# Queries and keys read already transposed, and a result written by one VectorE operation

### What is the reference?

```python
def _L0_cond_ref(query, key, value, braak_embed, braak_stages):
    bias = braak_embed[braak_stages][..., None]
    q = query + bias
    attn = jnp.einsum('bsd,btd->bst', q, key)
    attn = jax.nn.softmax(attn, axis=-1)
    return jnp.einsum('bst,btd->bsd', attn, value)
x = x + _L0_cond_ref(x, f, f, braak_embed, itok_B_0_5)
```

### Which lines change?

The host passes two more arrays, x and f re-laid so that each tile of queries or keys comes as 128 partitions of 512 with the contraction on the partitions. These are loaded per tile; the transposes of keys and queries are gone, and the splits read SBUF where they read PSUM. The bias is now spread along the free axis: the rows of bias go through DRAM and are read back broadcast to all partitions, one transfer per batch. VectorE computes the result from PSUM in one operation, and each tile is stored by itself. The scores get four PSUM banks, the transposed probabilities two. Nine matmuls on zeros run ahead of the first product, and the order of the terms in a product is turned round.

The diff, cut to its core: of the lines that are taken out, which stand in the kernel above, only some are shown.

```diff
-LEAD_K = 5
-LEAD_Q = 2
+LEAD_K_HI, LEAD_K_LO = 6, 5
+LEAD_BIAS, LEAD_Q_HI, LEAD_Q_LO = 4, 3, 2
+LEAD_V_HI, LEAD_V_LO = 2, 1
+LAG_SUM, LAG_PT, LAG_O, LAG_STORE = 1, 2, 3, 4
+LOAD_K, LOAD_Q, LOAD_V, LOAD_X = 8, 6, 5, 2
 UNROLL = 8
 FIRST = 11
+FIRST_Q = 2
...
-    x_sb = sb("x_sb", [P, 2 * C, D])
-    xb_sb = sb("xb_sb", [P, 2, R, P])
-    kb_sb = sb("kb_sb", [P, 2, R, P])
+    q_sb = sb("q_sb", [P, 8, C, P])
+    k_sb = sb("k_sb", [P, 8, S])
+    v_sb = sb("v_sb", [P, 8, D])
+    x_sb = sb("x_sb", [P, 8, D])
...
-    p_sb = sb("p_sb", [P, 2, S])
+    p_sb = sb("p_sb", [P, 4, S])
...
+    bias = sb("bias", [P, 2, C, P])
...
-    ps_s = [nc.alloc_psum_tensor(f"ps_s{n}", [P, S], F32) for n in range(2)]
+    idle_sb = sb("idle_sb", [P, S])
+    ps_s = [nc.alloc_psum_tensor(f"ps_s{n}", [P, S], F32) for n in range(4)]
     ps_o = [nc.alloc_psum_tensor(f"ps_o{n}", [P, D], F32) for n in range(2)]
-    ps_pT = nc.alloc_psum_tensor("ps_pT", [P, C, P], F32)
-    ps_q = nc.alloc_psum_tensor("ps_q", [P, C, P], F32)
-    ps_k = [nc.alloc_psum_tensor(f"ps_k{n}", [P, S], F32) for n in range(2)]
...
+            def load_queries(m, c):
+                if exists(m, c):
+                    sp.dma_start(q_sb[:, c % 8, :, :], x_t[2 * m + c // C, c % C, :, :, :]
+                                 ).then_inc(q_loaded[c % 8], 16)
+            def load_keys(m, c):
+                if exists(m, c):
+                    sp.dma_start(k_sb[:, c % 8, :], f_t[2 * m + c // C, c % C, :, :]).then_inc(k_loaded[c % 8], 16)
+            def load_values(m, c):
+                if exists(m, c):
+                    sp.dma_start(v_sb[:, c % 8, :], f[2 * m + c // C, P * (c % C):P * (c % C) + P, :]
+                                 ).then_inc(v_loaded[c % 8], 16)
+            def load_residual(m, c):
+                if exists(m, c):
+                    sp.dma_start(x_sb[:, c % 8, :], x[2 * m + c // C, P * (c % C):P * (c % C) + P, :]
+                                 ).then_inc(x_loaded[c % 8], 16)
+            def load_bias(m, b):
+                if exists(m, C * b):
+                    sp.dma_start(bias[:, b % 2, :, :],
+                                 scratch[bass.ds(2 * m + b, 1), :].broadcast_to([P, S])
+                                 ).then_inc(bias_loaded[b % 2], 16)
             def move_probabilities(m, c):
+                if exists(m, c):
+                    for a in QUADRANTS:
+                        sp.dma_start(pb_sb[Q * a:Q * a + Q, c % 4, :, :], p_sb[:, c % 4, P * a:P * a + P]
+                                     ).then_inc(moved[c % 4], 16)
+            def store(m, c):
+                if exists(m, c):
+                    sp.dma_start(out[2 * m + c // C, P * (c % C):P * (c % C) + P, :], o_sb[:, c % 4, :]
+                                 ).then_inc(stored[c % 4], 16)
             def step(m, c):
+                q_lo_before, v_lo_before = count(m, c + LOAD_Q - 7), count(m, c + LOAD_V - 7)
+                k_lo_before, q_before = count(m, c + LOAD_K - 7), count(m, c - c % C + C - FIRST_Q)
+                out_now = count(m, c - LAG_STORE + 1)
+                pT_before, exp_now = count(m, c - 3), count(m, c + 1)
+                if exists(m, c + LOAD_Q):
+                    reach(qlo_done, q_lo_before)
+                if exists(m, c + LOAD_V):
+                    reach(vlo_done, v_lo_before)
+                if exists(m, c + LOAD_K):
+                    reach(klo_done, k_lo_before)
+                if exists(m, c - LAG_STORE):
+                    reach(out_done, out_now)
+                if c % C == 1 and exists(m, c - 1 + 2 * C):
+                    reach(q_ready, q_before)
+                if exists(m, c):
+                    reach(pT_done, pT_before)
+                    reach(exp_done, exp_now)
+                move_probabilities(m, c)
+                store(m, c - LAG_STORE)
+                load_queries(m, c + LOAD_Q)
+                load_values(m, c + LOAD_V)
+                load_keys(m, c + LOAD_K)
+                load_residual(m, c + LOAD_X)
+                if c % C == 1:
+                    load_bias(m, c // C + 2)
...
             load_values(0, 0)
             load_values(0, 1)
+            load_keys(0, 4)
+            load_keys(0, 5)
+            load_queries(0, 3)
+            load_values(0, 2)
+            sp.wait_ge(rows_ready, 1)
+            sp.dma_start(scratch, rows_sb[:, :]).then_inc(rows_stored, 16)
+            load_values(0, 3)
+            sp.wait_ge(exp_done, 1)
+            move_probabilities(0, 0)
+            load_keys(0, 6)
+            load_queries(0, 4)
+            load_keys(0, 7)
+            load_values(0, 4)
+            load_queries(0, 5)
+            sp.wait_ge(rows_stored, 16)
+            sp.wait_ge(exp_done, 2)
+            move_probabilities(0, 1)
+            load_bias(0, 1)
+            load_residual(0, 0)
+            load_residual(0, 1)
+            sp.wait_ge(klo_done, 2)
+            sp.wait_ge(q_ready, C - FIRST_Q)
+            for c in range(2):
+                load_queries(0, c + LOAD_Q)
+                load_values(0, c + LOAD_V)
+                load_keys(0, c + LOAD_K)
+                load_residual(0, c + LOAD_X)
+            load_bias(0, 2)
...
+            def add_bias(m, c):
+                if not exists(m, c):
+                    return
+                if c % C == 0 or (isinstance(m, int) and UNROLL * m + c == FIRST_Q):
+                    wait(pool, bias_loaded[c // C % 2], m, 16, 16 * (c // 8 + 1))
+                wait(pool, q_loaded[c % 8], m, 16, 16 * (c // 8 + 1))
+                rows = bias[:, c // C % 2, c % C, :].rearrange("p (n s) -> p n s", n=1).broadcast_to([P, C, P])
+                pool.tensor_tensor(q_sb[:, c % 8, :, :], q_sb[:, c % 8, :, :], rows, ALU.add).then_inc(q_ready, 1)
+            def low_values(m, c):
+                if not exists(m, c):
+                    return
+                half, n = c // C % 2, c % C
                 wait(pool, vhi_done, m, 8, c + 1)
+                pool.tensor_tensor(v_lo[:, half, n, :], v_sb[:, c % 8, :], v_hi[:, half, n, :].bitcast(F32),
                                    ALU.subtract).then_inc(vlo_done, 1)
...
             def step(m, c):
+                add_bias(m, c + LEAD_BIAS)
+                low_values(m, c + LEAD_V_LO)
...
+                if not exists(m, c):
+                    return
+                if isinstance(m, int) and UNROLL * m + c < FIRST_Q:
+                    wait(act, first_q_ready, 0, 0, c + 1)
+                else:
+                    wait(act, q_ready, m, 8, c + 1 - FIRST_Q)
                 wait(act, scores_done, m, 8, c - 3)
-                act.activation(qT_hi[:, c % 4, :, :], ps_q[:, :, :], ACT.Copy).then_inc(qhi_done, 1)
+                act.activation(q_hi[:, c % 4, :, :], q_sb[:, c % 8, :, :], ACT.Copy).then_inc(qhi_done, 1)
             def high_keys(m, c):
+                if not exists(m, c):
+                    return
+                b, n = c // C, c % C
+                wait(act, k_loaded[c % 8], m, 16, 16 * (c // 8 + 1))
+                if n == 0:
                     wait(act, scores_done, m, 8, 4 * (b - 1))
-                act.activation(kT_hi[:, b % 2, j, :], ps_k[c % 2][:, :], ACT.Copy).then_inc(khi_done, 1)
+                act.activation(k_hi[:, b % 2, n, :], k_sb[:, c % 8, :], ACT.Copy).then_inc(khi_done, 1)
...
-                wait(act, moved[(c - 2) % 4], m, 128, 64 * ((c - 2) // 4 + 1))
-                wait(act, inv_done, m, 8, c - 3)
-                act.activation(p_sb[:, c % 2, :], ps_s[c % 2][:, :], ACT.Exp, bias=negmax[:, c % 4:c % 4 + 1],
+                act.activation(p_sb[:, c % 4, :], ps_s[c % 4][:, :], ACT.Exp, bias=negmax[:, c % 4:c % 4 + 1],
                                accum_out=rowsum[:, c % 4:c % 4 + 1]).then_inc(exp_done, 1)
...
             def step(m, c):
                 exponentials(m, c)
                 high_probabilities(m, c - LAG_PT)
+                high_keys(m, c + LEAD_K_HI)
+                high_queries(m, c + LEAD_Q_HI)
+                high_values(m, c + LEAD_V_HI)
...
+            def result(m, c):
+                if not exists(m, c):
+                    return
+                wait(dve, x_loaded[c % 8], m, 16, 16 * (c // 8 + 1))
+                wait(dve, stored[c % 4], m, 32, 16 * (c // 4))
+                wait(dve, inv_done, m, 8, c + 1)
+                wait(dve, values_done, m, 8, c + 1)
+                dve.scalar_tensor_tensor(o_sb[:, c % 4, :], ps_o[c % 2][:, :], rowinv[:, c % 8:c % 8 + 1],
+                                         x_sb[:, c % 8, :], ALU.mult, ALU.add).then_inc(out_done, 1)
+            def step(m, c):
+                maximum(m, c)
+                transpose_probabilities(m, c - LAG_PT)
+                low_keys(m, c + LEAD_K_LO)
+                low_probabilities(m, c - LAG_PT)
+                low_queries(m, c + LEAD_Q_LO)
+                inverse(m, c - LAG_SUM)
+                result(m, c - LAG_O)
...
```

(196 more changed lines are left out.)

159 lines of the change are left out of this document (42 added, 117 removed).

### What did one profiled run look like?

How to read it: one execution, slowest core, us unless ns; L and a number is a source line. 1 busy time by engine, 2 the same in 40 slices (tenths; PEclk the granted TensorE clock), 3 DMA queues, 4 the chain that set the end, 5 groups by cost and what they waited for, 6 DMA issues and landing times.

```text
span 740.7 us, 12698 instructions
## 1 busy us (share of the span) xinstructions
PE 711.8 (96%) x3074; PEld 576.2 (78%) x3074; DVE 577.6 (78%) x1031; ACT 438.5 (59%) x897; POOL 456.6 (62%) x389
## 2 busy tenths in 40 slices
PE   2699999999999999999999999999999999999997
PEld 1488877877888878888888878788788887878885
DVE  5778787888878888878888787788787888888852
ACT  2456655656655656656656566566566566566652
POOL 1455666666666566666666655666665766656653
PEclk9899999999999999999999999999999999999999
DMA  9999999999999999999999999999999999999943
GB/s 207 273 262 279 250 289 284 269 296 262 277 296 290 279 295 275 277 295 300 272 299 288 263 290 297 272 292 292 259 288 297 270 296 294 267 283 295 275 132 109
DMA packets 260661, 201.52 MB, mean 272 GB/s; under 512 B 14884, under 2 KB 211492, under 8 KB 260650
## 3 DMA queue, kind: packets, MB, share of 16 engines
q1 hardware_dynamic: 260650, 201.40, 110.4%
HBM read 134.23 MB, written 33.55 MB: 227 GB/s over the span
## 4 chain that ended last, share of the span: by engine, by line
SPq 21%; PE 20%; issue 19%; POOL 18%; DMA 16%; ACT 3%; DVE 1%; POOLq 1%; ACTq 0%
SPq L208 15%; DMA pb_sb<-p_sb 14%; PE ps_o L509 10%; PE ps_s L509 9%; POOL v_lo L281 7%; POOL o_sb L302 6%; POOL xb_sb L292 5%; SPq L188 2%; DMA xb_sb<-in_x 2%; SPq L202 2%; SPq L183 2%; ACT v_hi L342 1%; SPq L192 1%; ACT p_sb L358 1%; ACT qT_hi L324 1%
## 5 line engine op out<-in xcount | busy, mean ns | idle before, releaser
L281 POOL TENSOR_TENSOR v_lo<-v_sb,v_hi 128x512 fp32r<-128x512 f32 x128 | 165.8, 1295 | 239.2 <-ACT v_hi L342 239.0
L358 ACT ACTIVATE p_sb<-ps_s,negmax 128x512 f32<-128x512 f32 x128 | 88.2, 689 | 253.5 <-DVE negmax L454 125.9
L509 PE MATMUL ps_o<-v_hi,pT_lo 128*128 128x512 f32 x512 | 204.5, 399 | 8.7 <-DVE pT_lo L434 8.1
L509 PE MATMUL ps_s<-kT_hi,qT_lo 128*128 128x512 f32 x512 | 200.3, 391 | 9.2 <-DVE qT_lo L434 9.2
L509 PE MATMUL ps_o<-v_lo,pT_hi 128*128 128x512 f32 x512 | 200.3, 391 | 0.0
L509 PE MATMUL ps_o<-v_hi,pT_hi 128*128 128x512 f32 x512 | 200.2, 391 | 0.0
L509 PE MATMUL ps_s<-kT_lo,qT_hi 128*128 128x512 f32 x512 | 199.9, 390 | 0.0
L509 PE MATMUL ps_s<-kT_hi,qT_hi 128*128 128x512 f32 x512 | 199.7, 390 | 0.0
L302 POOL TENSOR_TENSOR o_sb<-o_sb,x_sb 128x512 f32<-128x512 f32 x128 | 165.4, 1292 | 28.6 <-ACT o_sb L369 28.5
L454 DVE TENSOR_REDUCE negmax<-ps_s 128x1 f32<-128x512 f32 x128 | 88.4, 691 | 91.1 <-PE ps_s L509 90.3
L292 POOL TENSOR_TENSOR xb_sb<-xb_sb,bias 128x512 f32<-128x512 f32 x128 | 134.7, 1053 | 12.4 <-DMA xb_sb<-in_x 12.4
(11 more groups left out here) (23 smaller groups left out, 534.6 us busy)
## 6 DMA issues: line engine op xcount, KB each, us to landing
kb_sb<-in_fside_BxSxS SPq DMA_DIRECT2D x128, 256.0 KB, 7.6
xb_sb<-in_x SPq DMA_DIRECT2D x128, 256.0 KB, 5.8
v_sb<-in_fside_BxSxS SPq DMA_DIRECT2D x32, 1024.0 KB, 6.5
x_sb<-in_x SPq DMA_DIRECT2D x64, 512.0 KB, 7.4
pb_sb<-p_sb SPq DMA_DIRECT2D x512, 64.0 KB, 5.0
out<-o_sb SPq DMA_DIRECT2D x64, 512.0 KB, 5.1
stage_i<-in_itok_B SPq DMA_DIRECT2D x1, 3.0 KB
embed_sb<-in_L_cond_braak_embed SPq DMA_DIRECT2D x1, 12.0 KB
```

The source lines that it names most:

```text
L281: pool.tensor_tensor(v_lo[:, half, j, :], v_sb[:, half, j, :], v_hi[:, half, j, :].bitcast(F32), ALU.subtract).then_inc(vlo_done, 1)
L358: act.activation(p_sb[:, c % 2, :], ps_s[c % 2][:, :], ACT.Exp, bias=negmax[:, c % 4:c % 4 + 1], accum_out=rowsum[:, c % 4:c % 4 + 1]).the ...
L509: last = pe.matmul(bank, lhs, rhs, start=(n == 0), stop=(n == len(terms) - 1))
```

### How long did it take before?

| | before |
|---|---|
| timed, median of 3 | 736.51 us (733.09 to 743.95) |
| the profiled execution, span | 740.7 us |
| TensorE busy | 711.8 us, 96% |
| VectorE busy | 577.6 us, 78% |
| ScalarE busy | 438.5 us, 59% |
| GpSimd busy | 456.6 us, 62% |
| moved by DMA | 201.52 MB, mean 272 GB/s |

### What happened to the run time?

The kernel now needs 2.0% more time.

| | before | after |
|---|---|---|
| timed, median | 736.46 us (733.09 to 743.95, 4 runs) | 751.43 us (750.92 to 752.33, 4 runs) |
| the profiled execution, span | 740.7 us | 749.0 us |
| first product starts | 16.07 us | 8.01 us |
| TensorE busy | 711.8 us | 717.9 us |
| VectorE busy | 577.6 us | 571.7 us |

The change makes the kernel slower, by about 2%: the ratio is 1.0202, with a 95% interval from 1.0162 to 1.0242. The profiled execution of before was the longest of its runs, so the two traces differ by 8.3 us where the medians differ by 15; what can be read from them is the 8.3.

A forecast was written before the change was run, and what follows sets the result against it. TensorE was taken as the bound outside start and end: 10 us to the first matmul + 698 us of matmuls + 13 us of later holes and tail = 721 us profiled; predicted time 719 us, range 707 to 748.

The forecast's parts named there:

- The 3072 matmuls need 698 us, and the kernel before is bound by TensorE between its start and its end: TensorE's steady stretch: one matmul per 0.227 us, read from 300 to 400 us, so 698 us for all 3072.
- The first product starts at 10 us instead of 16: Start of the kernel: first matmul at 10 us, against 16.07 us before, as keys need no transpose and loads are per tile.
- The later holes and the tail together are 13 us: TensorE behind its first matmul: holes and tail put at 13 us, against 26.6 us in the profile before.
- probabilities are sent ahead of later loads: Start of the kernel: one of the reasons given for a shorter start; no size of its own.
- An issue of one tile takes 0.48 us from start to start, which makes a tie at 5.46 us: SyncE's queue: smaller, simpler issues expected nearer 0.48 us than 0.57, so 5.46 us per tile against TensorE's 5.45.
- Otherwise 5.93 us per tile and 769 us: SyncE's queue, rival: issues stay at 0.57 us, 5.93 us per tile, about 769 us; slower by over 2% had chance 0.15.
- Without transposes VectorE gains, which saves little by itself: VectorE, steady stretch: loses two transposes of about 0.72 us per tile, gains the result at 0.68 us; little saved there.

### Why was the prediction wrong?

The prediction was 719 us, faster; the kernel took 751.43 us, slower by 2%. It named the place, SyncE's queue, and gave its issues too low a price; and it took the start to be far cheaper than it was.

The main cause of the outcome is that SyncE issues 9.25 transfers per tile in after, where before has 7.25, and needs 5.63 us for them without a wait, while TensorE needs 24 x 0.2267 = 5.44 us. In the profiled execution of before a tile took 5.54 us on the queue, with 31 us of waits between 100 and 700 us. With the residual loads and the stores alone put back into pairs the kernel took 734.13 us, and with only the residual loads issued from another queue 734.26 us; in both TensorE ran at 5.44 us per tile without a gap. That is 17 us of the 751.

- *The 3072 matmuls need 698 us, and the kernel before is bound by TensorE between its start and its end.* The 698 are right: 2648 matmuls run in 600 us once the queue has slack, which makes 696 us for all. The bound holds only roughly: before has 2599 matmuls in the same 600 us and loses 11.5 us over its steady stretch, which its 440 matmuls between 300 and 400 us don't show.
- *The first product starts at 10 us instead of 16.* Nearly: 8.0 us.
- *The later holes and the tail together are 13 us.* This step failed. Behind the first product TensorE lost 21 us until its 60th matmul, 20 us in the steady stretch, and 3.8 us at the tail. The 21 us were argued away with "probabilities are sent ahead of later loads": that was done, and it is what held up the keys and the bias behind waits for exponentials. With residual loads and stores in pairs and the early loads issued ahead of the moves the kernel took 724.55 us, against 734.13 with the pairs alone; with the early loads issued ahead and no pairs it took 741.59 us, against 751.43. So the order of the start costs about 10 us. The 20 us of the steady stretch belong to the next step.
- *An issue of one tile takes 0.48 us from start to start, which makes a tie at 5.46 us.* This step failed, and it decided the sign. The rows of before gave 0.57, and the 0.48 rested on no row. Measured from start to start, the five plain issues of a tile take 0.46 to 0.68 us each and 2.78 in sum, its share of the bias 0.16, which is 0.56 per issue; the four moves take 2.68 instead of 2.94. Together that is 5.63 us. An issue of half the bytes is no cheaper in proportion: 0.38 us for the residual in one tile, 0.39 for two tiles in before.
- *Otherwise 5.93 us per tile and 769 us.* The mechanism was right, a full queue that sets the pace; the time was too long, as the four moves take 2.68 us, not 2.94, and TensorE lost nothing from its 60th to its 720th matmul, though the queue took 5.63 us per tile there too.
- *Without transposes VectorE gains, which saves little by itself.* Right that it saves nothing. VectorE's busy time fell by only 6 us, as the result came to it (728 ns a tile) and the subtraction for the queries grew from 677 to 1122 ns, held up by GpSimd. With GpSimd's operations cut to 4 elements of each partition its median was 681 ns, and the kernel still took 746.93 us.

Of the 15 us between the medians the traces show 8.3; the execution of before that was profiled was the longest of its runs, so the other 7 us can't be placed in a trace.

### What carries over to other kernels?

Count the issues on each queue, at the time from start to start that the trace shows, and hold the sum against the period of the engine that bounds the kernel: a queue with almost no waits has no room for more, smaller transfers. If a queue is full, put transfers together or move some to another queue. Packets didn't show it here: their number fell by a third while the queue filled up. At the start of a pipeline look at what stands behind the first wait of an in-order queue: work that is needed soon and waits for nothing belongs ahead of it. Where that queue is the bound, the time that it waits at the start stays lost: with only the early loads put ahead of the moves it waited 9 us less for exponentials in its first 60 us, and the kernel was 10 us faster in the end.

### What did the runs show of the hardware?

The time that an issue takes doesn't go by its bytes. A load of a tile of keys, 256 KB on 128 partitions, took 0.34 us to issue in after, each half of it on 64 partitions 0.56 us when it was split in two, and a move of 64 KB into 32 partitions 0.59 us. In before three loads of 256 KB each into 32 partitions took 3.97 us together. What in the shape of a transfer makes it dear was not tried.

TensorE's clock is low after idle time here: in after the engine idles 3.63 us up to 22.84 us, and the granted clock averages 0.66 between 20 and 30 us, a mixture of its two levels, 2.4 and 1.2 GHz. The 12 matmuls behind that idle time start about 0.43 us apart, where those ahead of it started 0.23 apart, so part of the hole is paid a second time in slow matmuls.
